# Transformer layer on eight cores: PV as 64-row halves of the array, its two heads one step apart

### What is the reference?

```python
# x: (32, 2048, 1024), 16 heads of 64
def attn(x, W_qkv, W_o):
    qkv = jnp.einsum('bsd,ed->bse', x, W_qkv)
    q, k, v = ...                          # (B, 16, S, 64) each
    q, k = _rope(q, positions), _rope(k, positions)
    scores = jnp.einsum('bhqd,bhkd->bhqk', q, k) / jnp.sqrt(64.)
    scores = jnp.where(causal, scores, -jnp.inf)
    out = jnp.einsum('bhqk,bhkd->bhqd', jax.nn.softmax(scores, -1), v)
    return jnp.einsum('bsd,ed->bse', merge_heads(out), W_o)
x = x + attn(_layernorm(x), W_qkv, W_o)
x = x + ffn(_layernorm(x), ...)            # one of 8 small experts per sequence
```

### What does the change do?

Each PV matmul is split by key rows into two matmuls on 64 rows of the array that add to the same bank. In a step, two matmuls of the same kind stand together: one of either head, on different rows, head 1 one step behind head 0. First halves stand at the end of an iteration of TensorE's loop, behind the projections; second halves stand behind the scores of the next iteration, and wait for a new semaphore that the first halves raise. The evictions of PV, the sums and what follows on VectorE and GpSimd move one iteration later. The first hunk, left out, adds the semaphore s_pvf.

```diff
@@ -293,21 +293,35 @@
                                start=True, stop=True)
             ins.then_inc(s_s, 1)
 
-        def pv(s, i, h, s_done):
-            p, qb, j = STEPS[i]
-            I = s * NS + i
-            sg = max(0, j - 4 * qb) * 128
-            x = 2 * group(s, i) + h
-            e.wait_ge(s_exp, I + 1)
-            if diag(i):
-                e.wait_ge(s_msk, s * NDIAG + DIAG_AT[i] + 1)
-            if j == 0 and x >= 3:
-                e.wait_ge(s_pvev, x - 2)
-            e.matmul(bank(4 + x % 3)[:, sg:512],
-                     vsb[:, j * VW + p * 192 + 64 * h:j * VW + p * 192 + 64 * h + 128],
-                     PT[I % NPT][:, 512 * h + sg:512 * h + 512],
-                     start=(j == 0), stop=last(i),
-                     skip_group_check=True).then_inc(s_done, 1)
+        def pv_halves(s, m, first):
+            o = m % 2
+            if not first:
+                e.wait_ge(s_pvf, s * (NS + 1) + m)
+            for k in range(2):
+                h = k ^ o
+                i = m - h - (not first)
+                if not 0 <= i < NS:
+                    continue
+                p, qb, j = STEPS[i]
+                I = s * NS + i
+                sg = max(0, j - 4 * qb) * 128
+                x = 2 * group(s, i) + h
+                r = slice(64 * k, 64 * k + 64)
+                if first:
+                    e.wait_ge(s_exp, I + 1)
+                    if diag(i):
+                        e.wait_ge(s_msk, s * NDIAG + DIAG_AT[i] + 1)
+                    if j == 0 and x >= 3:
+                        e.wait_ge(s_pvev, x - 2)
+                ins = e.matmul(bank(4 + x % 3)[:, sg:512],
+                               vsb[r, j * VW + p * 192 + 64 * h:j * VW + p * 192 + 64 * h + 128],
+                               PT[I % NPT][r, 512 * h + sg:512 * h + 512],
+                               start=(j == 0 and first), stop=(last(i) and not first),
+                               skip_group_check=True)
+                if not first:
+                    ins.then_inc(s_pvb if h else s_pva, 1)
+            if first:
+                ins.then_inc(s_pvf, 1)
 
         def womm(s, t):
             n = s * NT + t
...
@@ -415,15 +429,13 @@
                 if k >= 2:
                     e.wait_ge(s_qkev, m - 1)
                 qkmm(m, 0, DC, 7 - k % 2)
-            for i in range(NS + LAG + 1):
+            for i in range(NS + LAG + 2):
                 if i < NS:
                     if i == 0:
                         e.wait_ge(s_vev, (s + 1) * NT)
                     scores(s, i)
-                if LAG <= i < NS + LAG:
-                    pv(s, i - LAG, 0, s_pva)
                 if i > LAG:
-                    pv(s, i - LAG - 1, 1, s_pvb)
+                    pv_halves(s, i - LAG, False)
                 J = job(i)
                 if J is not None:
                     m = s * NTIL + TPP + J
...
@@ -443,6 +455,8 @@
                     if x > 0:
                         e.wait_ge(s_yev, 32 * q + x)
                     ymm(q, x, 7)
+                if LAG <= i < NS + LAG + 1:
+                    pv_halves(s, i - LAG, True)
             for t in range(NT):
                 womm(s, t)
                 if t >= 3:
...
@@ -776,20 +790,20 @@
                 qkev(s * NTIL + k, 7 - k % 2)
                 if q >= 0 and k == 5:
                     select_up(q)
-            for i in range(NS + LAG + 3):
-                if LAG <= i < NS + LAG and last(i - LAG):
-                    pvev(s, i - LAG, 0, s_pva)
+            for i in range(NS + LAG + 4):
                 if LAG + 1 <= i < NS + LAG + 1 and last(i - LAG - 1):
-                    pvev(s, i - LAG - 1, 1, s_pvb)
+                    pvev(s, i - LAG - 1, 0, s_pva)
+                if LAG + 2 <= i < NS + LAG + 2 and last(i - LAG - 2):
+                    pvev(s, i - LAG - 2, 1, s_pvb)
                 J = job(i)
                 if J is not None and i % 5 == 2:
                     qkev(s * NTIL + TPP + J, 7)
                 if i < NS and y_at(i) is not None and q >= 0:
                     yadd(q, y_at(i), 7)
-                if LAG + 1 <= i < NS + LAG + 1 and last(i - LAG - 1):
-                    sums(group(s, i - LAG - 1))
                 if LAG + 2 <= i < NS + LAG + 2 and last(i - LAG - 2):
-                    spread(group(s, i - LAG - 2))
+                    sums(group(s, i - LAG - 2))
+                if LAG + 3 <= i < NS + LAG + 3 and last(i - LAG - 3):
+                    spread(group(s, i - LAG - 3))
             for t in range(NT):
                 n1 = (s + 1) * NT
                 if s + 1 < BC and t == NT - 1:
...
@@ -908,7 +922,7 @@
             for k in range(TPP):
                 rope_mul(s * NTIL + k)
                 rope_add(s * NTIL + k)
-            for i in range(NS + LAG + 4):
+            for i in range(NS + LAG + 5):
                 p, l = i // SPP, i % SPP
                 if 2 <= i < NS + 2 and diag(i - 2):
                     mask(s, i - 2)
```

More of the change, by code:

```diff
@@ L183, in build_program @@
     s_qk, s_qkev, s_rmul, s_rope = (sem(n) for n in ("qk_mm", "qk_ev", "rope_mul", "rope"))
-    s_s, s_exp, s_msk, s_pva, s_pvb, s_pvev, s_rc, s_rb, s_norm = (
-        sem(n) for n in ("s_mm", "exp", "mask", "pv_mmA", "pv_mmB", "pv_ev", "l_rcp", "l_rb", "norm"))
+    s_s, s_exp, s_msk, s_pvf, s_pva, s_pvb, s_pvev, s_rc, s_rb, s_norm = (
+        sem(n) for n in ("s_mm", "exp", "mask", "pv_first", "pv_mmA", "pv_mmB", "pv_ev", "l_rcp", "l_rb", "norm"))
     s_womm, s_x1, s_bn2, s_st2, s_ln2, s_rs2, s_t, s_zb, s_acc, s_ztr, s_zT = (
@@ L929, in gpsimd_program @@
                     rope_add(s * NTIL + TPP + job(i - 5))
-                if LAG + 3 <= i < NS + LAG + 3 and last(i - LAG - 3):
-                    normalise(group(s, i - LAG - 3))
+                if LAG + 4 <= i < NS + LAG + 4 and last(i - LAG - 4):
+                    normalise(group(s, i - LAG - 4))
             for t in range(NT):
```

### Where does the old version spend its time?

One profiled execution on the slowest core, in us unless ns is written; L12 is line 12 of the kernel. 1 busy time (PEld: TensorE's weight loads), 2 busy tenths in 40 slices (PEclk: granted clock), 3 DMA queues, 4 the chain that ended last, 5 costly groups with the idle time before them and its releaser, 6 DMA issues.

```text
span 2454.8 us, 41752 instructions; the slowest of 8 cores (2438.9 to 2454.8 us)
## 1 busy us (share of the span) xinstructions
PE 2115.5 (86%) x10491; PEld 791.7 (32%) x10696; DVE 1363.8 (56%) x2512; ACT 1371.0 (56%) x1755; POOL 1203.8 (49%) x1300
## 2 busy tenths in 40 slices
PE   4899999998888888889888888888988888888895
PEld 2433333244422222224432222222443222222242
DVE  4555555487445555549745545554964554544494
ACT  1267777854266666675326556666532665656751
POOL 0266666552355565545235555554524555555451
PEclk9999999999999999999999999999989998989996
DMA  7110000574012111167401111116740111111524
GB/s 182 44 19 10 10 15 5 129 223 147 26 38 58 44 44 44 45 160 243 138 27 52 44 44 44 54 42 161 239 150 18 44 44 44 44 48 48 138 70 146
DMA packets 52616, 191.62 MB, mean 78 GB/s; under 512 B 6446, under 2 KB 6574, under 8 KB 52146
## 3 DMA queue, kind: packets, MB, share of 16 engines
q1 hardware_dynamic: 42482, 153.27, 17.7%
q0 software_dynamic: 9920, 35.68, 8.9%
HBM read 163.75 MB, written 58.72 MB: 91 GB/s over the span
## 4 chain that ended last, share of the span: by engine, by line
PE 56%; DVE 24%; issue 11%; POOL 3%; DMA 2%; ACT 2%; DVEq 1%; another core or an unknown queue 1%; SPq 0%; ACTq 0%; POOLq 0%
PE ps L306 17%; PE ps L274 16%; PE ps L290 11%; PE ps L262 8%; DVE rb L622 3%; DVE nrm L621 3%; DVE qks L608 3%; DVE t1b L609 3%; DVE xr L730 2%; DVE xu L641 2%; POOL qks L837 2%; ACT PT L557 2%; DVE st6b L647 2%; DVE st6b L648 1%; PE ps L322 1%
## 5 line engine op out<-in xcount | busy, mean ns | idle before, releaser
L557 ACT ACTIVATE PT<-ps 128x1024 bf16<-128x1024 f32 (+3 forms) x1280 | 1108.4, 896 | 642.2 <-PE ps L290 582.4
L306 PE MATMUL ps<-PT,vsb 128*128 128x384 bf16 (+3 forms) x2489 | 696.8, 356 | 55.8 <-DVE rb L622 32.4
L274 PE MATMUL ps<-uT,wqkb 128*128 128x512 bf16 x1976 | 571.8, 393 | 103.8 <-DVE xr L730 69.5
L837 POOL TENSOR_TENSOR qks<-qks,ropeB_s 128x512 f32<-128x512 f32 x256 | 327.9, 1281 | 536.1 <-DVE t1b L609 533.3
L608 DVE LOAD_MASK_SELECT qks<-ps x256 | 3.2, 13 | 594.0 <-PE ps L274 507.5
L621 DVE COPY nrm<-ps 64x512 f32<-64x512 f32 x256 | 174.4, 681 | 234.7 <-PE ps L306 232.7
L274 PEld LDWEIGHTS ps<-uT,wqkb 128*128 128x128 bf16 x2048 | 191.3, 100 | 340.6 <-issue 179.8
L859 POOL TENSOR_TENSOR aT<-nrm,rb 128x512 bf16<-128x512 f32 x128 | 162.3, 1268 | 258.6 <-DVE rb L632 258.5
L306 PEld LDWEIGHTS ps<-PT,vsb 128*128 128x128 bf16 x2560 | 163.0, 97 | 319.3 <-issue 284.3
L290 PE MATMUL ps<-qk1q,qk1k 64*128 64x512 bf16 (+3 forms) x1280 | 231.6, 356 | 13.5 <-ACT PT L557 6.2
L262 PE MATMUL ps<-wvb,uT 128*128 128x512 bf16 x990 | 238.9, 394 | 3.3 <-issue 1.9
(11 more groups left out here) (95 smaller groups left out, 1668.6 us busy)
## 6 DMA issues: line engine op xcount, KB each, us to landing
xa<-x SPq DMA_DIRECT2D x64, 512.0 KB, 4.4
xu<-x SPq DMA_DIRECT2D x50, 512.0 KB, 10.3
xr<-x_d SPq DMA_DIRECT2D x48, 512.0 KB, 3.7
out<-xr SPq DMA_DIRECT2D x48, 512.0 KB, 2.6
x_d<-xu SPq DMA_DIRECT2D x42, 512.0 KB, 4.7
wqkb<-wqk POOLq DMA_DIRECT2D x32, 512.0 KB, 5.5
wvb<-wv POOLq DMA_DIRECT2D x16, 512.0 KB, 16.7
wob<-wo POOLq DMA_DIRECT2D x16, 512.0 KB, 15.6
```

The lines of the kernel that those rows point to most:

```text
L274: ins = e.matmul(bank(b), wqk[P % 2][:, (w * DC + c) * 128:(w * DC + c + 1) * 128], uT[:, c * S + qb * 512:c * S + qb * 512 + 512], start= ...
L306: e.matmul(bank(4 + x % 3)[:, sg:512], vsb[:, j * VW + p * 192 + 64 * h:j * VW + p * 192 + 64 * h + 128], PT[I % NPT][:, 512 * h + sg:512 ...
L557: e.activation(dst, src, AF.Exp, bias=-CSHIFT, scale=0.125).then_inc(s_exp, 1)
L837: e.tensor_mul(qks[m % 2][:, :], qks[m % 2][:, :], ropeB[:, qb * 512:qb * 512 + 512]).then_inc(s_rmul, 1)
```

### How fast was the old version?

| | before |
|---|---|
| time, median of 3 | 2454.6 us (2448.17 to 2513.26) |
| span of the profiled execution, slowest core | 2454.8 us (cores: 2438.9 to 2454.8) |
| TensorE busy | 2115.5 us, 86% |
| ScalarE, VectorE, GpSimd busy | 56%, 56%, 49% |
| L306, PV matmuls | 696.8 us busy; idle before 55.8, of it 32.4 behind VectorE's transpose L622 |
| L290, scores matmuls (two entries) | 231.6 and 232.8 us busy |
| L274, Q and K projections | 571.8 us busy; idle before 103.8, of it 69.5 behind L730 |
| L608 and L609, rope eviction on VectorE | 732 and 674 ns each |
| L557, exponential on ScalarE | 1108.4 us busy, 896 ns each; idle before 642.2, of it 582.4 behind scores |

### Faster or slower?

The edit cost 7.3% of the run time.

| | before | changed |
|---|---|---|
| time, median | 2454.69 us (4 runs) | 2633.25 us (4 runs) |
| ratio, 95% interval | 1 | 1.0728 (1.0698 to 1.0758) |
| granted TensorE clock, median of the cores of either die | 0.963, 0.959 | 0.940, 0.940 |
| TensorE's waits for VectorE in and just before attention (three lines, four rows) | 182.9 us | 144.5 us |
| ScalarE's exponentials, idle before | 642.2 us | 795.0 us |

The kernel became 7.3% slower, 179 us, outside the range given. One of the four runs of either kernel was in a slower state at a lower granted clock (2513.26 and 2808.22 us); the ratio compares the others. Lines of the page of the changed kernel: first the busy times, then groups with busy time, mean, and the idle time before them with what ended most of it.

The account below looks back on a forecast made before the run. The prediction took TensorE to bound the attention stage. It added 20 us (stall less savings on TensorE) and 45 us (VectorE's later evictions) to 2454.6 us, giving about 2515 us, range 2430 to 2600.

Parts of the forecast that it names:

- TensorE sets the time of attention.: Attention stage: TensorE runs almost without idle time and ScalarE's exponential waits for it, so only its stream per step counts.
- A stall of 0.1 us per step: TensorE, second halves waiting for first halves with one scores pair between: estimated 0.1 us per step, +0.5 per five steps.
- Most of the stall is paid back by the steps without projections: Two of five attention steps save at most 0.2 us each, leaving about +0.1 per five, some 20 us in all.
- The 64-row form as such is no loss where projections stand between.: TensorE steps with projections: one entry and one stagger remain, 0.10 + 0.11 + 3 x 0.22, again about 0.86 us.
- VectorE's later evictions cost 45 us.: Head evictions behind rope eviction delay the next bank 1.4 us or the output add 0.6 us: about 45 us.
- The sign.: Whole kernel: slower by over 2% had chance 0.50, within 2% 0.35, faster by over 2% 0.15.
- the 65 us that the forecast added: Whole kernel: 20 us from TensorE's stall less savings and 45 us from VectorE, on top of 2454.6 us.
- a stagger of 0.1 us in a scores pair: TensorE scores pair: its two 64-row matmuls overlap, about 0.1 us apart, so 0.32 us against 0.22 for one pass.

### Why the forecast had the sign right and the size wrong

The main cause of the 179 us is TensorE's wait on itself. Second halves go to the bank that the first halves have just fed from the other 64 rows, and the kernel makes them wait until these are complete. For first halves of 512 columns that takes 0.54 us from their start, whether the scores pair in between has 512 or 128 columns, and only that one scores pair stood there. With each head held to one set of rows and every matmul kept, the kernel took 2621.33 us with the wait and 2512.5 us without it, in place of 2633.25 us. The wait is worth 109 to 121 us.

- *TensorE sets the time of attention.* Right: a stall of 0.1 to 0.25 us per step on TensorE alone became over a hundred microseconds.
- *A stall of 0.1 us per step, as an estimate from the 0.55 us after which ScalarE follows its scores.* The mechanism and the latency were right, 0.54 measured. The size was a little low: 0.1 holds only under scores of 512 columns. Under 384, 256 and 128 columns, 12 of 40 steps, the stall is 0.15, 0.21 and 0.25, because narrow scores cover less of the latency. The forecast's own number times 1280 steps, 128 us, was already near the measured cost.
- *Most of the stall is paid back by the steps without projections, up to 0.2 us each, which leaves 20 us.* This is the step that failed. From one scores pair to the next, the 508 steps that hold neither projections nor expert-layer matmuls took 0.86 us in mean before and 1.02 us in the changed kernel: instead of saving 0.1 net of the stall they lost 0.16. The stall is one part. The other is that the first halves there started one after the other and not side by side (four PV matmuls in 0.69 us; 0.49 without the wait); what ties this to the wait was not looked into. Even without the wait the mean was 0.89, and 0.83 with a seventh buffer for the exponentials as well. Single steps did take 0.71, but in the stretch shown the next one took 1.29, 0.46 of it waiting for ScalarE, whose full exponential takes 1.02 us. Time saved on TensorE met another engine and was mostly given back.
- *The 64-row form as such is no loss where projections stand between.* Borne out in the main: without the wait the pairs follow each other at 0.22 us as counted, and steps with projections took 1.61 us in mean (1.59 before, 1.68 in the changed kernel).
- *VectorE's later evictions cost 45 us.* Wrong. With that order alone the kernel took 0.9975 of the time before. The later bank was real (32.4 to 118.0 us of waiting), but the projections and expert-layer matmuls behind it then found the output adds and evictions done (69.5 to 28.1 and 52.6 to 6.7). The forecast added a delay on one line and did not take off what the same delay spares on the next.
- *The sign.* Of the 65 us that the forecast added, 45 came from this VectorE term, which measured nothing; that it leaned to slower was right in part by luck. (Its terms add up to 2520 us, not 2515.)
- *Not foreseen: the ring of exponentials.* Exponential I waits for the second half of step I - 6, which moved behind the scores of its own iteration. A seventh buffer alone gave 2603.57 us, 30 us less than the changed kernel; added to the kernel without the wait, it gave 2486.55 us in place of 2512.5.
- *The clock is a companion, not the main cause.* The mean granted clock fell from about 0.961 to 0.940. Its records hold the full level, 2.4 GHz, and half of it, so the time at half level is (1 - 0.940) x 2 x 2628 = 315 us against 191 before. Two estimates of its price: the kernel with one set of rows and the wait had 0.954, 240 us by the same sum, and was 12 us faster, so that the 124 us more than before would cost some 20; and in one execution of the changed kernel the core at 0.951 took 2608.1 us and the one at 0.937 took 2631.2, which makes the 0.021 some 35 us. Both put the whole difference down to the clock. Why it fell was not tested; the 109 us of the wait were measured at nearly the same clock (0.954 with the wait, 0.955 and 0.952 without).

By the runs, of 179 us: 109 for the wait, 12 that went when the rows were fixed and the mask opened (with a higher clock, 0.954), 26 for the ring, and 32 that remain unsettled between waits for ScalarE, waits for banks and the clock.

The Trainium skill, "TensorEngine Tiling (Array Packing)", section "Gotcha 1: PSUM Pressure", says that different row tiles cannot access one PSUM bank at the same time and that software has to see to it. The kernel's wait follows that rule; no run here left the wait out while the rows still changed, so the rule itself was not tried.

### What carries over to other kernels?

When an accumulation moves from one part of the array to another, count the latency from start to release (0.54 us here, though the matmuls themselves took 0.22) and put work between for the rest, 0.32 us here, at its narrowest; or let a bank be fed from one part only. No run here tried the first of these; standing the first halves ahead of the projections would be one way. A wait of an engine on itself is not listed as a wait for anybody, and the matmuls look busy: find it as a distance between two starts that does not change with the work between them, or as "issue" time ahead of the weight loads (742.2 us for PV here, 439.6 without the wait). When a consumer moves one iteration later, recount every ring that it frees, and sum all waits of the bound engine before calling one that grew a cost.

### What did the hardware show that was not expected?

- Release of a matmul pair to its own engine takes as long as to another, for 512 columns: second halves start 0.54 us after first halves, and a full exponential starts 0.54 to 0.55 us after its scores. The second halves start 0.15 us after the end of the first halves' record (413.70 + 0.39 to 414.24). The Trainium skill, "Perfetto Trace Analysis", section "Tensor Engine Instruction (MATMUL, LD_WEIGHTS)", says that this recorded end is estimated and that the semaphore is pushed once PSUM has acknowledged the writes; a delay behind the record agrees with it.
- Pairs on 64 rows run in a row without a stagger between pairs: 0.22 us from first halves to scores and 0.21 to 0.22 from scores to second halves, all at 512 columns (in the kernel without the wait: starts at 404.73, 404.95, 405.17). What was read as a stagger of 0.1 us in a scores pair is the passage from 64-row to 128-row work: in the changed kernel 64-row second halves also take 0.33 us to the projections behind them (414.24 to 414.57). The Trainium skill, "TensorEngine Tiling (Array Packing)", section "Key Properties", says that a change of tiling mode drains the engine; the 0.1 us at each change agrees.
